# Layer 0 of a two-layer transformer kernel: the projection of the divided queries on unsplit F32 operands

## The chip, the cores and the metric

The kernel runs on all 8 NeuronCores of one Trainium2 chip, as one program on each core. A core has five engines with queues of their own: TensorE (PE, matmuls, and its weight loads PEld), VectorE (DVE), ScalarE (ACT), GpSimd (POOL) and SyncE (SP), which here issues the DMAs. They meet only in semaphores. The metric is the device time in microseconds of the slowest core.

## The reference, cut to what matters

There are two layers. Each normalizes its input `x` (2048 tokens of 256 channels) and adds an attention part and a feed-forward part to it. Layer 0 has a linear attention with 16 heads of 16 channels and a gated feed-forward of 1024 units, of which in every group of four the two largest magnitudes are kept; layer 1 has a causal softmax attention with 16 heads of 128 channels and a mixture of experts. The change is in layer 0's attention:

```
qp = elu(q) + 1                       # features of the queries
kp = elu(k) + 1
kv = einsum('bhsd,bhse->bhde', kp, v)
z  = einsum('bhsd,bhd->bhs', qp, kp.sum(axis=2))[..., None]
attn = einsum('bhsd,bhde->bhse', qp, kv) / (z + EPS)
out = attn.transpose(0, 2, 1, 3).reshape(b, s, HID)
return out @ o_w.T + o_b
x = x + attention(xn) + ffn(xn)
```

## The kernel before

**Precision.** The kernel computes in F32. Where TensorE multiplies, most operands are split into two `float32r` parts: a high part that ScalarE makes by a copy, and a low part, the rest, that VectorE or GpSimd makes by a subtraction. A product is then three matmuls (`PARTS`: high by high, high by low, low by high). Some small products are done on F32 operands as they are: `key_sum`, the bias term in `values`, `denominators`, all transposes, and in the second half `in_own_order` (line 1492), which multiplies two tiles of 128x256 by a permutation.

**Layer 0 on every core.** Each core computes layer 0 for all 2048 tokens, in four chunks of 512 (`n` = 0 to 3). First come the queries, the key features and their sums over all tokens. Then `outer_weights` multiplies the 16x16 blocks of key times value of each head by the output weights, into one PSUM bank: `mo`, 256x256. The attention's output for a chunk is then: the query features `qp`, divided by the denominator of their head and token (`broadcast` spreads the reciprocals `zr` over the channels, `divide` multiplies), times `mo`. That last product is `project`; it adds onto the PSUM banks in which `down`, the feed-forward's second product, accumulates. `second_add` then adds both to `x` in `acc`, and the second normalization and transposes (`second_turn`) follow.

**The order of the work** is written out by hand, one list for each engine, and each entry waits on semaphores. On TensorE a chunk in the loop is: `gate_up(n, 0)` to `gate_up(n, 3)`, `down(n-1, 1)`, `project(n-1)`, `gate_up(n, 4)`, `broadcast(n)`, `gate_up(n, 5)` to `gate_up(n, 7)`, `down(n, 0)`. Chunk 0's divisions are thus projected during chunk 1, and `project(3)` stands after the loop, between `down(3, 1)` and `own_queries(2)`. The three PSUM pairs of the ring (`pair_free`) are handed on: a pair waits until what was in it three entries before has been read.

On VectorE, `member(n, i)` (silu of gate times up) frees a pair; `compare`, `count` and `keep` find the two largest of four; `kept_lo(g)` makes the low parts of the kept products in four pieces, for which `down` waits; `divide(n)` comes after `member(n, 4)`. At the start of the loop VectorE's order is `keep(0)`, the reciprocal, `mo_lo`'s subtraction, `member(0, 6)`, `kept_lo(0)`, `divide(0)`, `member(0, 7)`, `compare(1)`, `count(1)`, `member(1, 0)`, `keep(1)`, `member(1, 1)`, `kept_lo(1)`, `member(1, 2)`.

On ScalarE, `silu(n, i)`, `magnitude(n, i)` and `kept_hi(g)` serve the same units, and `shares_hi(n)` (line 683) copies the high part of the divided queries into `ats[0]`, after `silu(n, 5)`. In the loop at `n` = 1 it also copies the high part of layer 1's query weights (line 770), behind `silu(1, 1)`.

On GpSimd, the queue after the weights of layer 0 is: `shares_lo(0)` (line 843); the low part of layer 1's query weights (line 881), which waits for ScalarE's line 770; `shares_lo(1)`, `output_bias(2)`, `shares_lo(2)`, `output_bias(3)`, `shares_lo(3)`; then the key weights (line 848). `output_bias(n)` (line 839) adds the output bias onto `acc` of a chunk, once the chunk was normalized the first time; `second_add(n)` waits for it.

The split parts `mos` of `mo` and `ats` of the divided queries lie in the places of weights that are no longer needed, in `w0h` (high) and `w0l` (low); that is why the profile names them so. Layer 0 and the second half are two blocks: every engine finishes the first before any begins the second.

Of the kernel before, what the change touches and what calls it, by code (L numbers as in the profile page):

```python
# [31 lines left out]
OFF_Q = 0  # L32
# [94 lines left out]
def layer0(nc, d, m, sem):  # L127
# [31 lines left out]


    zr = bkv
    mos = [x[:, OFF_Q:OFF_Q + KT * D].rearrange("p (k o) -> p k o", k=KT) for x in (wh, wl)]
    zrs = [x[:, OFF_KV:OFF_KV + CH] for x in (wh, wl)]
    ats = [x[:, OFF_KV + CH:OFF_GU].rearrange("p (k c) -> p k c", k=KT) for x in (wh, wl)]


    wqst, wqs = stg[:, 0, 0:KT * QP * P], [m[x][:].rearrange("p k x -> p (k x)") for x in ("xoh", "xol")]
# [13 lines left out]
    own_in = [sem(f"a_own_in{n}") for n in range(NCH)]  # L181
    (id_in, b_in, c_in, wq_in, causal_in, st_rdy, var_rdy, sqrt_rdy, rstd_rdy, w_hi, w_lo, wq_hi, wq_lo, wk_hi, wk_lo, set_rdy, hd_rdy, xn_rdy, bo_add,
     xT_ps, xh_rdy, xl_rdy, q_ps, nbq_rdy, minq_rdy, expq_rdy, qf_rdy, k_ps, ks_rdy, mink_rdy, expk_rdy, kf_rdy, kf_hi, kf_lo, ksum_rdy, tk_hi, tk_lo,
     kx_ps, kx_hi, kx_lo, z_ps, kz_rdy, kvT_ps, kvm_rdy, z_rdy, zr_hi, zr_lo, kv_hi, kv_lo, mo_ps, mo_hi, mo_lo,
     g_ps, gu_ps, sg_rdy, h_rdy, ab_rdy, win_rdy, cnt_rdy, hm_rdy, hs_hi, hs_lo, y_ps, y_add, zb_ps, at_rdy, at_hi, at_lo,
     st2_rdy, var2_rdy, sqrt2_rdy, rstd2_rdy, xn2_rdy, xT2_ps, xT2_hi, xT2_lo, xn_hi, xn_lo,
     lq_ps, lq_hi, lq_lo, qk_ps, qk_hi, qk_lo) = [sem("a_" + s) for s in (
         "id_in b_in c_in wq_in causal_in st_rdy var_rdy sqrt_rdy rstd_rdy w_hi w_lo wq_hi wq_lo wk_hi wk_lo set_rdy hd_rdy xn_rdy bo_add "
         "xT_ps xh_rdy xl_rdy q_ps nbq_rdy minq_rdy expq_rdy qf_rdy k_ps ks_rdy mink_rdy expk_rdy kf_rdy kf_hi kf_lo ksum_rdy tk_hi tk_lo "
         "kx_ps kx_hi kx_lo z_ps kz_rdy kvT_ps kvm_rdy z_rdy zr_hi zr_lo kv_hi kv_lo mo_ps mo_hi mo_lo "  # L190
         "g_ps gu_ps sg_rdy h_rdy ab_rdy win_rdy cnt_rdy hm_rdy hs_hi hs_lo y_ps y_add zb_ps at_rdy at_hi at_lo "
         "st2_rdy var2_rdy sqrt2_rdy rstd2_rdy xn2_rdy xT2_ps xT2_hi xT2_lo xn_hi xn_lo "
         "lq_ps lq_hi lq_lo qk_ps qk_hi qk_lo").split()]
    m["qk_hi"], m["qk_lo"], m["causal_in"] = qk_hi, qk_lo, causal_in
# [50 lines left out]
    with nc.Block() as block:  # L245
# [64 lines left out]
        def _(pe):  # L310
# [138 lines left out]
            def down(n, s):  # L449
                if s == 0:  # L450
                    if n:
                        pe.wait_ge(y_add, n)
                    else:
                        pe.wait_ge(mo_lo, 1)
                        pe.wait_ge(zr_hi, 1)
                if n == 0:
                    pe.wait_ge(w_hi, DN_PIECE + s + 1)
                    pe.wait_ge(w_lo, DN_PIECE + s + 1)
                pe.wait_ge(hs_hi, n * NI0 + 4 * s + 4)
                pe.wait_ge(hs_lo, n * NI0 + 4 * s + 4)  # L460
                for t in range(TC):
                    c = 0
                    for j in range(4):
                        for a, b in PARTS:
                            o = OFF_DN + (s * 4 + j) * D
                            e = nc.tensor.matmul(ps[:, t // 2, (t % 2) * D:(t % 2 + 1) * D], hs[a][:, j, t * P:(t + 1) * P], w[b][:, o:o + D],  # L466
                                                 start=s == 0 and t % 2 == 0 and c == 0, stop=False, skip_group_check=True)
                            c += 1
                e.then_inc(y_ps, 1)
# [12 lines left out]

            def project(n):

                pe.wait_ge(mo_lo, 1)
                pe.wait_ge(at_hi, n + 1)
                pe.wait_ge(at_lo, n + 1)
                for t in range(TC):
                    i = 0
                    for h in range(KT):  # L490
                        for a, b in PARTS:
                            e = nc.tensor.matmul(ps[:, t // 2, (t % 2) * D:(t % 2 + 1) * D], ats[a][:, h, t * P:(t + 1) * P], mos[b][:, h, :],
                                                 start=False, stop=t % 2 == 1 and i == 5, skip_group_check=True)
# [100 lines left out]
        def _(act):  # L594
# [80 lines left out]
                    act.wait_ge(xT2_ps, n * KT + k + 1)  # L675
                    nc.scalar.activation(xTh[:, k, cols(n)], ps[:, pair("turn2", n) + k, :], ACT.Copy).then_inc(xT2_hi, 1)

            def shares_hi(n):
                act.wait_ge(at_rdy, n + 1)
                if n:  # L680

                    act.wait_ge(y_ps, 3 * n)
                nc.scalar.activation(ats[0], qp[:, :, cols(n)], ACT.Copy).then_inc(at_hi, 1)

            def own_query_hi(n):
                if n == 0:
                    act.wait_ge(c_in, 64)
# [63 lines left out]
            nc.scalar.activation(zr[:], ps[:, 1, :], ACT.Identity, bias=eps[:, 0:1]).then_inc(zr_hi, 1)  # L751
            silu(0, 6)
            act.wait_ge(mo_ps, 1)
            nc.scalar.activation(mos[0].rearrange("p k o -> p (k o)"), ps[:, 0, :], ACT.Copy).then_inc(mo_hi, 1)
            act.wait_ge(z_rdy, 1)
            nc.scalar.activation(zrs[0], zr[:], ACT.Copy).then_inc(zr_hi, 1)
            weights_hi(8)
# [3 lines left out]
            silu(0, 7)  # L761
            magnitude(0, 6)
            magnitude(0, 7)
            shares_hi(0)
            for n in range(1, NCH):
                silu(n, 0)
                silu(n, 1)
                if n == 1:
                    act.wait_ge(wq_in, 16)
                    nc.scalar.activation(wqs[0], wqst, ACT.Copy).then_inc(wq_hi, 1)  # L770
                kept_hi(2 * n - 1)
                silu(n, 2)
                if n >= 2:
                    second_input_hi(n - 2)
                magnitude(n, 0)
                magnitude(n, 1)
                silu(n, 3)
                magnitude(n, 2)
                magnitude(n, 3)
                kept_hi(2 * n)  # L780
                silu(n, 4)
                silu(n, 5)
                shares_hi(n)
                silu(n, 6)
# [26 lines left out]
        def _(pool):  # L811
# [26 lines left out]
                pool.wait_ge(xn_rdy, (n + 1) * TC)  # L838
                nc.gpsimd.tensor_tensor(acc[:, tiles(n), :], acc[:, tiles(n), :], bo[:].unsqueeze(1).broadcast_to([P, TC, D]), ALU.add).then_inc(bo_add, 1)

            def shares_lo(n):
                pool.wait_ge(at_hi, n + 1)
                nc.gpsimd.tensor_tensor(ats[1], qp[:, :, cols(n)], ats[0].bitcast(F32), ALU.subtract).then_inc(at_lo, 1)

            def key_weights_lo(k):
                pool.wait_ge(wk_hi, k + 1)
                a = WK[k]
# [28 lines left out]
            pool.wait_ge(zr_hi, 2)  # L876
            nc.gpsimd.tensor_tensor(zrs[1], zr[:], zrs[0].bitcast(F32), ALU.subtract).then_inc(zr_lo, 1)
            weights_lo(8)
            shares_lo(0)
            pool.wait_ge(wq_hi, 1)  # L880
            nc.gpsimd.tensor_tensor(wqs[1], wqst, wqs[0].bitcast(F32), ALU.subtract).then_inc(wq_lo, 1)
            for n in range(1, NCH):
                shares_lo(n)
                if n + 1 < NCH:
                    output_bias(n + 1)
            key_weights_lo(0)
# [11 lines left out]
        def _(dve):  # L898
# [185 lines left out]
            for n in range(1, 3):  # L1084
# [3 lines left out]
                if n == 1:  # L1088
# [882 lines left out]
```

## Time and profile before

| | |
|---|---|
| median of 2 runs | 601.15 us (600.2 to 602.09) |
| the profiled execution's own time | 601.23 us |
| its span, slowest core | 599.3 us (cores from 590.9 to 599.3) |
| mean granted TensorE clock, by core | 0.971 to 0.978 |
| TensorE busy | 555.9 us (93%) |
| VectorE busy | 354.1 us (59%) |
| ScalarE busy | 305.7 us (51%) |
| GpSimd busy | 160.1 us (27%) |

The span runs from the first to the last instruction of a core; the profiled execution's own time is 1.9 us more. Busy times of TensorE overlap: a matmul's record lasts longer than the distance to the next one's start, so the cost of a matmul in a stream is read from the distances of the starts. The granted clock is told as a share of 2.4 GHz.

### The profile page before, as it was taken

The page shows a single profiled execution, that of the slowest core. Times are in us where ns is not written, and L with a number is a line of the kernel's source. Part 1 is how long each engine was busy: PE and PEld are TensorE (multiplying, and loading weights), DVE is VectorE, ACT ScalarE, POOL GpSimd, SP SyncE. Part 2 cuts the span into 40 slices and gives each one's busy share as a digit, 9 for nine tenths or more (in the row PEclk, how much of TensorE's full clock was granted, in tenths as well). Part 3 has the DMA queues.
Part 4 walks back from the last instruction along what each step waited for, and adds up shares of the span by engine and source line. Part 5 has one row for each costly group of instructions (what it writes and reads, how often), then busy time and mean ns, then how long its engine had stood idle before and what let it go on. Part 6 is the DMA issues. An engine that isn't in the chain of part 4 may idle for free.

```text
span 599.3 us, 9612 instructions; the slowest of 8 cores (590.9 to 599.3 us)
## 1 busy us (share of the span) xinstructions
PE 555.9 (93%) x3702; PEld 503.9 (84%) x3702; DVE 354.1 (59%) x681; ACT 305.7 (51%) x561; POOL 160.1 (27%) x88
## 2 busy tenths in 40 slices
PE   4679994999999998977999999999999999999998
PEld 3569872888888987866899899999999999999997
DVE  4955469897888979563444445545444444433544
ACT  2678743344736455463344444444445444576663
POOL 0457772303011011483002000000000000098883
PEclk9789996999999999989799999999999999999999
DMA  8411100110000000104101100000001000075872
GB/s 176 166 54 32 40 19 25 46 37 4 2 2 5 1 5 4 26 16 83 46 2 36 36 0 2 1 1 1 2 1 38 1 1 1 2 263 152 254 227 72
DMA packets 15454, 28.17 MB, mean 47 GB/s; under 512 B 2465, under 2 KB 9266, under 8 KB 15410
## 3 DMA queue, kind: packets, MB, share of 16 engines
q1 hardware_dynamic: 15410, 27.58, 16.1%
q8 instruction: 29, 0.48, 0.3%
q14 instruction: 15, 0.12, 0.1%
HBM read 27.03 MB, written 0.28 MB: 46 GB/s over the span
## 4 chain that ended last, share of the span: by engine, by line
PE 52%; DMA 1%; DVE 0%; SPq 0%; ACT 0%; issue 0%; DVEq 0%
PE ps L1423 16%; PE ps L1392 15%; PE ps L1504 6%; PE ps L1413 5%; PE ps L1514 3%; PE ps L1468 2%; PE ps L1482 2%; DMA tie<-in_tie 1%; PE ps L1431 1%; PE ps L1442 0%; PE ps L1399 0%; DVE wgl L1837 0%; PE ps L1492 0%; DVE w0l L1736 0%; ACT w0h L1580 0%
## 5 line engine op out<-in xcount | busy, mean ns | idle before, releaser
L1706 DVE TENSOR_REDUCE mx<-ps 128x1 f32<-128x1024 f32 (+7 forms) x48 | 42.5, 910 | 105.9 <-PE ps L1392 100.3
L1699 POOL TENSOR_TENSOR w0l<-stg,w0h 128x768 fp32r<-128x768 f32 (+1 forms) x19 | 38.7, 2059 | 235.9 <-ACT w0h L1607 235.8
L1423 PE MATMUL ps<-w0h 128*128 128x256 f32 x272 | 78.2, 288 | 0.0
L1423 PE MATMUL ps<-w0h,w0l 128*128 128x256 f32 x272 | 76.9, 283 | 0.0
L1423 PE MATMUL ps<-w0l,w0h 128*128 128x256 f32 x272 | 76.9, 283 | 0.0
L1580 ACT ACTIVATE w0h<-ps 128x512 fp32r<-128x512 f32 x68 | 37.3, 596 | 64.6 <-PE ps L1413 64.4
L1392 PE MATMUL ps<-xTh,qkh 128*128 128x512 f32 (+2 forms) x158 | 62.0, 392 | 0.5 <-PEq L245 0.5
L1573 ACT ACTIVATE pr<-ps,nb 128x1024 f32<-128x1024 f32 (+7 forms) x48 | 41.1, 863 | 40.5 <-DVE nb L1716 33.5
L1392 PE MATMUL ps<-xTh,qkl 128*128 128x512 f32 (+2 forms) x158 | 57.9, 367 | 0.0
L1392 PE MATMUL ps<-xTl,qkh 128*128 128x512 f32 (+2 forms) x158 | 57.9, 367 | 0.0
L1736 DVE TENSOR_TENSOR w0l<-ps,w0h 128x512 fp32r<-128x512 f32 x68 | 43.9, 685 | 15.6 <-ACT w0h L1580 15.6
L1423 PEld LDWEIGHTS ps<-w0h 128*128 128x128 f32 x272 | 52.2, 192 | 0.0
L1423 PEld LDWEIGHTS ps<-w0l,w0h 128*128 128x128 f32 x272 | 52.1, 191 | 0.0
L1423 PEld LDWEIGHTS ps<-w0h,w0l 128*128 128x128 f32 x272 | 52.0, 191 | 0.0
L445 PE MATMUL ps<-xTh,w0h 128*128 128x512 f32 x128 | 51.4, 401 | 0.0
L445 PE MATMUL ps<-xTl,w0h 128*128 128x512 f32 x128 | 50.5, 394 | 0.0
L445 PE MATMUL ps<-xTh,w0l 128*128 128x512 f32 x128 | 50.4, 393 | 0.0
L466 PE MATMUL ps<-w0h,hsh 128*128 128x256 f32 x128 | 36.3, 284 | 1.0 <-DVE hsl L994 1.0
L1413 PE MATMUL ps<-ident,pr 128*128 128x128 f32 x272 | 36.5, 277 | 0.7 <-DVE w0l L1736 0.6
L466 PE MATMUL ps<-w0l,hsh 128*128 128x256 f32 x128 | 36.2, 283 | 0.0
L466 PE MATMUL ps<-w0h,hsl 128*128 128x256 f32 x128 | 36.2, 283 | 0.0
L1413 PEld LDWEIGHTS ps<-ident,pr 128*128 128x128 f32 x272 | 32.1, 143 | 4.5 <-issue 1.3
(272 smaller groups left out, 1547.7 us busy)
## 6 DMA issues: line engine op xcount, KB each, us to landing
pr<-in_wexp SPq DMA_DIRECT2D x13, 384.0 KB, 4.9
stg<-in_wexp SPq DMA_DIRECT2D x12, 384.0 KB, 5.6
stg<-in_w SPq DMA_DIRECT2D x7, 512.0 KB, 3.7
stg<-in_wk SPq DMA_DIRECT2D x4, 512.0 KB, 4.4
stg<-in_wv SPq DMA_DIRECT2D x4, 512.0 KB, 9.9
stg<-in_wo SPq DMA_DIRECT2D x4, 512.0 KB, 3.6
acc<-in_x SPq DMA_DIRECT2D x3, 512.0 KB, 12.3
cst<-ctab SPq DMA_DIRECT2D x11, 128.0 KB, 3.6
```

The lines of the kernel that those rows point to most:

```text
L445: e = nc.tensor.matmul(ps[:, pair("gu", u) + g, :], w[a][:, o:o + P], x[b][:, k, cols(n)], start=c == 0, stop=c == 5)
L466: e = nc.tensor.matmul(ps[:, t // 2, (t % 2) * D:(t % 2 + 1) * D], hs[a][:, j, t * P:(t + 1) * P], w[b][:, o:o + D], start=s == 0 and t % ...
L1392: e = nc.tensor.matmul(flat(a, a + w), place(qk[x], j, g)[:, k, :], xT[y][:, k, tok:tok + w], start=n == 0, stop=n == 5 and not ends, skip ...
L1413: e = nc.tensor.transpose(ps[:, turned(c), k * P:(k + 1) * P], pr[i % 2][:, t * P:(t + 1) * P], ident[:])
L1423: e = nc.tensor.matmul(ps[:, 6 + u % 2, 0:D], pt[a][:, t, :], w[b][:, token_tile(t - at):token_tile(t - at) + D], start=t == at and k == 0 ...
L1504: e = nc.tensor.matmul(ps[:, bank(u), z * OWN:(z + 1) * OWN], ring[a][u % RING][:, c + k * P:c + (k + 1) * P], xo[b][:, k, :], start=i == ...
L1514: e = nc.tensor.matmul(ps[:, Y + t, 0:D], hp[a][:, u % HSLOTS, t * P:(t + 1) * P], ring[b][u % RING][:, W2:W2 + D], start=False, stop=u == ...
L1573: nc.scalar.activation(pr[i % 2][:, a:b], flat(a, b), ACT.Exp, bias=nb[:, i % 2, k:k + 1], scale=SCALE, accum_out=rs[:, i, x:x + 1]).then_ ...
L1580: nc.scalar.activation(pth[:, c * TC:(c + 1) * TC, :], ps[:, turned(c), :].rearrange("p (t x) -> p t x", x=P), ACT.Copy).then_inc(pt_hi, 1)
L1699: nc.gpsimd.tensor_tensor(b, staged(k), a.bitcast(F32), ALU.subtract).then_inc(w_lo, 1)
L1706: nc.vector.tensor_reduce(mx[:, i % 2, x:x + 1], flat(a, b), AX.X, ALU.max).then_inc(mx_rdy, 1)
L1736: nc.vector.tensor_tensor(ptl[:, c * TC:(c + 1) * TC, :], ps[:, turned(c), :].rearrange("p (t x) -> p t x", x=P), pth[:, c * TC:(c + 1) * ...
```

## The change

`mo` is copied once, as F32, into `mo32`, which lies where its high part lay; its low part is dropped. `divide` writes the divided queries as F32 into `at32`, where their high part lay, and no longer in place; it first waits until the projection of the previous chunk has read `at32` (for chunk 0, until `mo` is formed). `shares_hi` on ScalarE and `shares_lo` on GpSimd are dropped, in all four chunks. `project` multiplies the F32 operands: for each of 4 token tiles and 2 halves of the channels one matmul in place of three. The waits on `mo_lo` and on the two parts of the shares become waits on `mo_rdy` and `at_rdy`. The core of the diff:

```diff
-    mos = [x[:, OFF_Q:OFF_Q + KT * D].rearrange("p (k o) -> p k o", k=KT) for x in (wh, wl)]
+    mo32 = nc.alloc_sbuf_tensor_at("mo32", [P, KT, D], F32, offset=AT["w0h"] + OFF_Q * 4)
-    ats = [x[:, OFF_KV + CH:OFF_GU].rearrange("p (k c) -> p k c", k=KT) for x in (wh, wl)]
+    at32 = nc.alloc_sbuf_tensor_at("at32", [P, KT, CH], F32, offset=AT["w0h"] + (OFF_KV + CH) * 4)
...
             def project(n):
-                pe.wait_ge(mo_lo, 1)
-                pe.wait_ge(at_hi, n + 1)
-                pe.wait_ge(at_lo, n + 1)
+                pe.wait_ge(mo_rdy, 1)
+                pe.wait_ge(at_rdy, n + 1)
                 for t in range(TC):
-                    i = 0
                     for h in range(KT):
-                        for a, b in PARTS:
-                            e = nc.tensor.matmul(ps[:, t // 2, (t % 2) * D:(t % 2 + 1) * D], ats[a][:, h, t * P:(t + 1) * P], mos[b][:, h, :],
-                                                 start=False, stop=t % 2 == 1 and i == 5, skip_group_check=True)
-                            i += 1
+                        e = nc.tensor.matmul(ps[:, t // 2, (t % 2) * D:(t % 2 + 1) * D], at32[:, h, t * P:(t + 1) * P], mo32[:, h, :],
+                                             start=False, stop=t % 2 == 1 and h == 1, skip_group_check=True)
                 e.then_inc(y_ps, 1)
...
-            def shares_hi(n):
-                act.wait_ge(at_rdy, n + 1)
-                if n:
-                    act.wait_ge(y_ps, 3 * n)
-                nc.scalar.activation(ats[0], qp[:, :, cols(n)], ACT.Copy).then_inc(at_hi, 1)
...
-            nc.scalar.activation(mos[0].rearrange("p k o -> p (k o)"), ps[:, 0, :], ACT.Copy).then_inc(mo_hi, 1)
+            nc.scalar.activation(mo32[:].rearrange("p k o -> p (k o)"), ps[:, 0, :], ACT.Copy).then_inc(mo_rdy, 1)
...
-            def shares_lo(n):
-                pool.wait_ge(at_hi, n + 1)
-                nc.gpsimd.tensor_tensor(ats[1], qp[:, :, cols(n)], ats[0].bitcast(F32), ALU.subtract).then_inc(at_lo, 1)
...
-            shares_lo(0)
             pool.wait_ge(wq_hi, 1)
             nc.gpsimd.tensor_tensor(wqs[1], wqst, wqs[0].bitcast(F32), ALU.subtract).then_inc(wq_lo, 1)
             for n in range(1, NCH):
-                shares_lo(n)
                 if n + 1 < NCH:
                     output_bias(n + 1)
...
             def divide(n):
                 dve.wait_ge(zb_ps, n + 1)
-                a, b = qp[:, :, cols(n)], pair("bc", n)
-                nc.vector.tensor_tensor(a, a, ps[:, b:b + KT, :], ALU.mult).then_inc(at_rdy, 1)
+                if n:
+                    dve.wait_ge(y_ps, 3 * n)
+                else:
+                    dve.wait_ge(mo_ps, 1)
+                b = pair("bc", n)
+                nc.vector.tensor_tensor(at32[:], qp[:, :, cols(n)], ps[:, b:b + KT, :], ALU.mult).then_inc(at_rdy, 1)
...
-            dve.wait_ge(mo_hi, 1)
-            nc.vector.tensor_tensor(mos[1].rearrange("p k o -> p (k o)"), ps[:, 0, :], mos[0].rearrange("p k o -> p (k o)").bitcast(F32),
-                                    ALU.subtract).then_inc(mo_lo, 1)
```

## Rows read from the trace of the kernel before

**Rows 1.** The page: busy time, share and instructions by engine; the chain that ended last.
```profile
PE 555.9 (93%) x3702; PEld 503.9 (84%) x3702; DVE 354.1 (59%) x681; ACT 305.7 (51%) x561; POOL 160.1 (27%) x88
...
PE 52%; DMA 1%; DVE 0%; SPq 0%; ACT 0%; issue 0%; DVEq 0%
```
**Rows 2.** Stretch: length, busy us (instructions) by engine, granted clock, DMA share, GB/s.
```profile
129.00:149.60 20.60, 20.60 (x124) 17.95 (x123) 17.52 (x33) 9.28 (x15) 4.77 (x2) 1.00 0.01 4
```
**Rows 3.** Timeline of TensorE, `project(0)`: start, length, engine, line, operation [idle before].
```profile
129.00 0.28 PE L492 MATMUL ps<-w0h 128*128 128x256 f32 x1
...
131.88 0.40 PE L445 MATMUL ps<-xTh,w0h 128*128 128x512 f32 x1
```
**Rows 4.** Line 1492 alone (min/median/max ns), and TensorE's timeline around it.
```profile
L1492 PE MATMUL ps<-o,perm x4: 377/378/379, 547.1 to 547.7; 128*128 128x256 f32 x4
...
547.08 1.02 PE L1492 MATMUL ps<-o,perm 128*128 128x256 f32 x4
...
548.06 0.28 PE L1504 MATMUL ps<-xol,w0h 128*128 128x256 f32 x1
```
**Rows 5.** Timelines around `project(3)` and after it: TensorE, VectorE, GpSimd.
```profile
247.73 0.40 PE L516 MATMUL ps<-xTh,xoh 128*128 128x512 f32 x1
...
255.28 0.69 PE L502 MATMUL ps<-ident,acc 128*128 128x128 f32 x3 [1.52 <-DVE w0l L1034]
...
251.19 1.74 DVE L1010 TENSOR_SCALAR rstd<-mv 128x4 f32<-128x4 f32 x1
...
248.13 4.77 POOL L848 TENSOR_TENSOR w0l<-stg,w0h 128x1024 fp32r<-128x1024 f32 x2 [15.44 <-ACT w0h L702]
```
**Rows 6.** Timeline of ScalarE around the start of the loop.
```profile
107.42 1.05 ACT L683 ACTIVATE w0h<-qp 128x1024 fp32r<-128x1024 f32 x1
113.19 0.60 ACT L641 ACTIVATE sg<-ps 128x512 f32<-128x512 f32 x1 [4.72 <-PE ps L445]
...
116.41 0.62 ACT L770 ACTIVATE xoh<-stg 128x512 fp32r<-128x512 f32 x1
```
**Rows 7.** Timeline of VectorE: `mo_lo`'s subtraction and `kept_lo(0)`.
```profile
97.48 0.63 DVE L1114 TENSOR_TENSOR w0l<-ps,w0h 128x512 fp32r<-128x512 f32 x1
...
99.73 4.54 DVE L994 TENSOR_TENSOR hsl<-hh,hsh 128x512 fp32r<-128x512 f32 x4 [1.03 <-ACT hsh L660]
```
**Rows 8.** Timeline of VectorE: `compare(1)`, `keep(1)`, `kept_lo(1)`, `compare(2)`.
```profile
107.55 5.70 DVE L969 TENSOR_TENSOR win<-ab 128x1536 bf16<-128x1536 f32 x3 [0.76 <-ACT ab L651]
...
116.42 3.60 DVE L989 SCALAR_TENSOR_TENSOR hh<-cnt,hh 128x512 f32<-128x512 bf16 x4
...
120.54 2.48 DVE L994 TENSOR_TENSOR hsl<-hh,hsh 128x512 fp32r<-128x512 f32 x4
...
124.97 3.50 DVE L969 TENSOR_TENSOR win<-ab 128x1536 bf16<-128x1536 f32 x3 [0.76 <-ACT ab L651]
```
**Rows 9.** Timeline of GpSimd from the last weights of layer 0 to `output_bias(3)`.
```profile
99.54 2.37 POOL L816 TENSOR_TENSOR w0l<-stg,w0h 128x1024 fp32r<-128x1024 f32 x1
108.55 3.02 POOL L843 TENSOR_TENSOR w0l<-qp,w0h 128x1024 fp32r<-128x1024 f32 x1 [6.64 <-ACT w0h L683]
117.11 1.76 POOL L881 TENSOR_TENSOR xol<-stg,xoh 128x512 fp32r<-128x512 f32 x1 [5.54 <-ACT xoh L770]
...
141.51 2.40 POOL L839 TENSOR_TENSOR acc<-acc,bo 128x1024 f32<-128x1024 f32 x1
...
179.94 2.41 POOL L839 TENSOR_TENSOR acc<-acc,bo 128x1024 f32<-128x1024 f32 x1
```
**Rows 10.** Timeline of TensorE: the end of `gate_up(1, 3)`, the start of `down(0, 1)`.
```profile
122.29 0.39 PE L445 MATMUL ps<-xTh,w0l 128*128 128x512 f32 x1
123.17 0.36 PE L466 MATMUL ps<-w0h,hsh 128*128 128x256 f32 x1 [0.50 <-DVE hsl L994]
```
**Rows 11.** TensorE's timeline after a wait in `keys(1)`, and the stretch behind it.
```profile
36.45 0.58 PE L367 MATMUL ps<-w0h,xTh 128*128 128x256 f32 x1 [2.42 <-DVE qp L930]
...
36.40:39.60 3.20, 3.15 (x14) 3.15 (x15) 0.11 (x1) 3.17 (x5) 3.09 (x2) 0.50 0.00 0
```

More of the change, by code:

```diff
@@ L183, in layer0 @@
      xT_ps, xh_rdy, xl_rdy, q_ps, nbq_rdy, minq_rdy, expq_rdy, qf_rdy, k_ps, ks_rdy, mink_rdy, expk_rdy, kf_rdy, kf_hi, kf_lo, ksum_rdy, tk_hi, tk_lo,
-     kx_ps, kx_hi, kx_lo, z_ps, kz_rdy, kvT_ps, kvm_rdy, z_rdy, zr_hi, zr_lo, kv_hi, kv_lo, mo_ps, mo_hi, mo_lo,
-     g_ps, gu_ps, sg_rdy, h_rdy, ab_rdy, win_rdy, cnt_rdy, hm_rdy, hs_hi, hs_lo, y_ps, y_add, zb_ps, at_rdy, at_hi, at_lo,
+     kx_ps, kx_hi, kx_lo, z_ps, kz_rdy, kvT_ps, kvm_rdy, z_rdy, zr_hi, zr_lo, kv_hi, kv_lo, mo_ps, mo_rdy,
+     g_ps, gu_ps, sg_rdy, h_rdy, ab_rdy, win_rdy, cnt_rdy, hm_rdy, hs_hi, hs_lo, y_ps, y_add, zb_ps, at_rdy,
      st2_rdy, var2_rdy, sqrt2_rdy, rstd2_rdy, xn2_rdy, xT2_ps, xT2_hi, xT2_lo, xn_hi, xn_lo,
@@ L189, in layer0 @@
          "xT_ps xh_rdy xl_rdy q_ps nbq_rdy minq_rdy expq_rdy qf_rdy k_ps ks_rdy mink_rdy expk_rdy kf_rdy kf_hi kf_lo ksum_rdy tk_hi tk_lo "
-         "kx_ps kx_hi kx_lo z_ps kz_rdy kvT_ps kvm_rdy z_rdy zr_hi zr_lo kv_hi kv_lo mo_ps mo_hi mo_lo "
-         "g_ps gu_ps sg_rdy h_rdy ab_rdy win_rdy cnt_rdy hm_rdy hs_hi hs_lo y_ps y_add zb_ps at_rdy at_hi at_lo "
+         "kx_ps kx_hi kx_lo z_ps kz_rdy kvT_ps kvm_rdy z_rdy zr_hi zr_lo kv_hi kv_lo mo_ps mo_rdy "
+         "g_ps gu_ps sg_rdy h_rdy ab_rdy win_rdy cnt_rdy hm_rdy hs_hi hs_lo y_ps y_add zb_ps at_rdy "
          "st2_rdy var2_rdy sqrt2_rdy rstd2_rdy xn2_rdy xT2_ps xT2_hi xT2_lo xn_hi xn_lo "
@@ L483, in project @@
             def project(n):
-                pe.wait_ge(mo_lo, 1)
-                pe.wait_ge(at_hi, n + 1)
-                pe.wait_ge(at_lo, n + 1)
+                pe.wait_ge(mo_rdy, 1)
+                pe.wait_ge(at_rdy, n + 1)
                 for t in range(TC):
-                    i = 0
                     for h in range(KT):
-                        for a, b in PARTS:
-                            e = nc.tensor.matmul(ps[:, t // 2, (t % 2) * D:(t % 2 + 1) * D], ats[a][:, h, t * P:(t + 1) * P], mos[b][:, h, :],
-                                                 start=False, stop=t % 2 == 1 and i == 5, skip_group_check=True)
-                            i += 1
+                        e = nc.tensor.matmul(ps[:, t // 2, (t % 2) * D:(t % 2 + 1) * D], at32[:, h, t * P:(t + 1) * P], mo32[:, h, :],
+                                             start=False, stop=t % 2 == 1 and h == 1, skip_group_check=True)
                 e.then_inc(y_ps, 1)
@@ L763, in _ @@
             magnitude(0, 7)
-            shares_hi(0)
             for n in range(1, NCH):
@@ L782, in _ @@
                 silu(n, 5)
-                shares_hi(n)
                 silu(n, 6)
```

## The prediction

> **What bounds the kernel now.** I read the busy shares first: TensorE is busy for 93% of the span, 555.9 of 599.3 us, and the chain that ended last is mostly TensorE [rows 1]. A share is only an average, so I then asked for the stage in which the edited code runs. Between 129.0 and 149.6 us TensorE is busy for all of 20.60 us at full clock, while VectorE has 17.52, ScalarE 9.28 and GpSimd 4.77 [rows 2]. So in the gate/up/down loop of layer 0, work taken from ScalarE and GpSimd buys nothing by itself; a TensorE microsecond added there is paid, and one in which TensorE is kept waiting too. What shifts TensorE there shifts everything after it, because the two halves of the kernel are separate blocks that all engines leave together.
>
> **The projection on TensorE.** Before, one chunk's projection is 24 matmuls, from the start at 129.00 to the next work at 131.88: 2.88 us, a step of 0.120 each [rows 3]. The price of an unsplit F32 matmul of the same shape (128x128 stationary, 256 columns) is in the trace: `in_own_order` writes two of them, and the trace has four records of line 1492, so each F32 matmul becomes two records. The first starts at 547.08, the four last 1.02 us together and 0.378 each (start of the last: 547.08 + 1.02 - 0.38 = 547.72), so the step is 0.64 / 3 = 0.213 us. The cross-check: from 547.08 to the regularly spaced split matmul at 548.06 are 0.98 us, less one split step of 0.12, over four: 0.215 [rows 4]. Eight F32 matmuls are 16 records: 16 x 0.213 = 3.41 us against 2.88. **A third of the matmuls, and 0.53 us more per chunk.** Bounds: the split step of 0.120 per record gives 1.92 (-0.96 a chunk); records that don't overlap at all, 0.378 each, give 6.0 (+3.2). I take the measured step, as the shape is the same.
>
> The Trainium skill, "FP8 and Floating Point Precision", TensorE Precision Notes, says a true FP32 product takes four passes through the array; two records at twice the split stream's time, as here, agree with it. The skill's "Perfetto Trace Analysis", Engine Utilization, halves the output rate for FP32_LOW_HIGH; read per matmul of the program that would speak for this change, and it is a rival below.
>
> Three of the four projections stand in the full loop: 3 x 0.53 = +1.6 us. The fourth ends at 247.73, in the tail. What follows it there: VectorE adds, makes statistics, and then its tiny `rstd` operation (128x4) at 251.19 takes 1.74 us, because GpSimd has run two key-weight subtractions from 248.13 for 4.77 us, to 252.90 [rows 5]. Those were started by `down(3, 1)`, before the projection. TensorE itself waits 1.52 us at 255.28 for what follows from that. Half a microsecond more in the projection disappears in these two waits: 0 (bound 0.53).
>
> **What is removed on ScalarE, VectorE and GpSimd.** ScalarE's `shares_hi` (four of 1.05 us): the next thing ScalarE did after the first was wait 4.72 us for TensorE, at 113.19 [rows 6]; worth 0 as long as such waits are there, at most 1.05 otherwise (`silu` and the copies behind it would then be late next). VectorE's `mo_lo` (0.63 us): VectorE then waits 1.03 us for ScalarE at 99.73 [rows 7]; 0, because the wait takes its place. `shares_lo(0)` on GpSimd is different: it holds VectorE up. `compare(1)` at 107.55 takes 5.70 us where the same three instructions take 3.50 at 124.97, and beside it GpSimd's `shares_lo(0)` at 108.55 takes 3.02, where its entries of the same size take 2.40 at 141.51 [rows 8, 9]. Likewise the four pieces of `kept_lo(0)` take 4.54 instead of the 2.48 at 120.54 while GpSimd runs 2.37 us from 99.54, and `keep(1)` at 116.42 takes 3.60 beside GpSimd's 117.11 entry [rows 7 to 9]. Two readers of SBUF on these two engines exclude each other, instruction by instruction, and GpSimd gets its turn at VectorE's next instruction border. So VectorE gains 2.2 us at `compare(1)`. Only 0.50 of that is worth anything: TensorE's wait for `kept_lo(1)` at 123.17 [rows 10].
>
> **What is rewritten.** `mo` is still one ScalarE copy of 512 columns and the division still one VectorE product of 1024, with another target: 0 (the same sizes). The division's new wait (the previous projection done, or `mo` formed) holds nothing: it stood behind `broadcast(n)`, which TensorE runs after that projection, and for chunk 0 after `outer_weights`. Were it late, `member(n, 5)` and the pair after it would be. TensorE's waits for the high and low shares become one for the division, which VectorE made in the chunk before: 0.
>
> **What is moved: the output bias.** GpSimd's queue was `shares_lo(1)`, `output_bias(2)`, `shares_lo(2)`, `output_bias(3)`. The shares waited for chunk 1's and 2's divisions and so held the bias additions back to 141.51 and 179.94, where they took 2.40 and 2.41 [rows 9]. Without the shares nothing holds them (their inputs are long there): both follow directly on the query-weight subtraction, which starts at 117.11 behind ScalarE's copy at 116.41 [rows 6, 9]. They are 128x1024 additions of two SBUF operands, just what blocks VectorE, and they land on `kept_lo(1)`, for which TensorE already waits.
>
> New order on VectorE: `compare(1)` ends at 111.0, the counts at 113.6 (today they and one `member` of some 0.6 us fill the time from 113.25 to 116.42 [rows 8]), `member(1, 0)` then waits for the up product, six matmuls behind the gate product that `silu` read at 113.19 [rows 6], to about 114.5, `keep(1)` runs 115.1 to 117.6, `member(1, 1)` to 118.2. GpSimd's query-weight subtraction ends about 118.8. `kept_lo(1)`'s four pieces (2.48 together) want to start at 118.2; they get 0.6 of waiting for that, and two bias additions of 2.4 slip in at their borders: 118.2 + 0.6 + 4.8 + 2.5 = 126.1. TensorE is ready for `down(0, 1)` at 122.7 (its last gate/up record starts at 122.29 and lasts 0.39) and went on at 123.17 before [rows 10]. **It now goes on at about 126.2: +3.0 us**, and the 0.50 gain is gone too. Bounds: -0.5 if VectorE isn't held at all, +3.6 if a further piece is held. Later work isn't hurt again: VectorE runs 3.0 us later than before and TensorE at least as much, with the same distances between them.
>
> **The clock.** A TensorE idle time of 3.5 us is new. The nearest row: after 2.42 us idle, TensorE started at 36.45, and the granted clock from 36.40 to 39.60 was 0.50, the lower of its two levels (1.2 of 2.4 GHz): 3.2 us at half, worth 1.6 us [rows 11]. After 0.50 us idle nothing of the kind. The new wait is longer than that nearest one, so I count it: +1.6 (bounds 0 and 1.6; a second fall from shifted waits in the tail would be another 1.6).
>
> **The sum.** +1.6 (three projections) + 3.0 (late `kept_lo(1)`) + 1.6 (clock) = +6.2 us. The profiled execution took 601.2 us (span 599.3 and 1.9 around it), the median of the runs is 601.15: no correction. **Forecast 607.4 us**, +1.0%.
>
> **The rivals.**
> - *No clock fall.* As above without the last term: 605.8. For it: a granted clock that stays through a wait, as it did at 0.50 us.
> - *The bias additions don't hold VectorE up.* If GpSimd has to wait for VectorE's whole run of pieces, `kept_lo(1)` ends near 120.8, the 0.50 wait goes, and only the matmuls remain: 601.2 + 1.6 - 0.5 = 602.3. For it: at 141.51 and 179.94 they ran in 2.40. Against it: all three overlaps named above have VectorE held.
> - *An F32 matmul costs what one split matmul costs* (the other side). Place: the four projections. Price: 8 x 0.12 = 0.96 a chunk, -1.92, three times -5.8; with +4.6 for wait and clock, 600.0 us, not slower. It decides once a projection is under 1.35 us (2.88 - 4.6 / 3). Against it: the 0.213 step per record and two records per matmul [rows 4]. At one record's price per matmul, 8 x 0.213 = 1.70 us, it is 601.2 + 4.6 - 3.5 = 602.3. The halved rate of the skill's "Perfetto Trace Analysis", taken per matmul, is this last case.
> - *The lateness grows.* A held `member` or `compare` delays a later gate/up pair as well, or a second clock fall comes: 609 and more.
>
> **How the numbers follow.** Forecast 0.50; no clock fall 0.17; bias harmless 0.20; cheap F32 0.04, at half rate 0.03; growth 0.06. The two first hold 0.67, so the range reaches down to the third case, 602.3, and up to forecast plus one more fall and 0.6 of bound: **602 to 610**. 2% is 12 us, about what a measurement here tells from no change. Nothing above reaches 613, and 589 would need cheap F32 and luck: faster 0.01, same 0.96, slower 0.03.
>
> **What would show it.** In the changed profile: 16 records per projection at a step of 0.21 (wrong at 0.12 or 8 records); GpSimd's two bias additions back to back near 119 to 125; `kept_lo(1)` pieces of over 2 us; TensorE waiting about 3.5 us for VectorE before `down(0, 1)`, then a granted clock of 0.5 for some 3 us; in the tail the same start of TensorE after the 1.5 us wait, counted from `down(3, 1)`. A TensorE wait of under 0.5 us there would refute the main term.

## The result

The changed kernel took 608.28 us (median of 11 runs, 605.55 to 623.4), the kernel before 601.85 (10 runs). In some executions of any of these kernels the cores of one die show a lower granted clock and the time is longer (the 623.4 us here); ratios and mean spans leave them out. The ratio is 1.0112, with a 95% interval of 1.0089 to 1.0135: slower by 1.1%. The forecast was 607.4, in a range of 602 to 610. A third of the matmuls of one product, and less work on three other engines, made the kernel slower.

The profiled execution took 606.84 us, with a span of 605.1 us on core 0. The page's first part, busy time and instructions by engine, answers to [rows 1]:

```profile
PE 558.6 (92%) x3670; PEld 504.9 (83%) x3670; DVE 354.0 (59%) x680; ACT 300.9 (50%) x557; POOL 150.3 (25%) x84
```

ScalarE does 4.8 us less and GpSimd 9.8 us less, as intended. TensorE has 32 records fewer, not the 64 that eight records in place of 24, four times, would give: a projection went from 24 to 16. Its busy time rose from 555.9 to 558.6 all the same.

**The projection.** Line 489 is the F32 projection. The timeline of TensorE (start, length, operation) of `project(0)` and the work that follows it:

```profile
134.22 3.62 PE L489 MATMUL ps<-mo,at 128*128 128x256 f32 x16
...
137.49 0.58 PE L445 MATMUL ps<-xTh,w0h 128*128 128x512 f32 x1
...
140.53 0.50 PE L480 MATMUL ps<-w0h,hdb 32*128 32x512 f32 x1
```

and the line's summary (min/median/max in ns):

```profile
L489 PE MATMUL ps<-mo,at x64: 377/379/381, 134.2 to 255.8; 128*128 128x256 f32 x64
```

Eight matmuls are 16 records of 0.379 us each. The last starts at 134.22 + 3.62 - 0.38 = 137.46, so the step is 3.24 / 15 = 0.216 us. From the start of the projection to the start of the next `broadcast` are 6.31 us, where it was 5.72 (2.88 of it the projection, [rows 3]): +0.59 a chunk.

**The bias additions and `kept_lo(1)`.** GpSimd's timeline, answering to [rows 9]:

```profile
100.37 2.36 POOL L803 TENSOR_TENSOR w0l<-stg,w0h 128x1024 fp32r<-128x1024 f32 x1
118.37 1.76 POOL L863 TENSOR_TENSOR xol<-stg,xoh 128x512 fp32r<-128x512 f32 x1 [15.64 <-ACT xoh L758]
120.08 5.61 POOL L826 TENSOR_TENSOR acc<-acc,bo 128x1024 f32<-128x1024 f32 x2
```

VectorE's timeline of the same stretch, answering to [rows 8]: `compare(1)`, `keep(1)`, `kept_lo(1)`, `compare(2)`:

```profile
108.83 3.50 DVE L950 TENSOR_TENSOR win<-ab 128x1536 bf16<-128x1536 f32 x3 [0.76 <-ACT ab L647]
...
116.48 2.49 DVE L970 SCALAR_TENSOR_TENSOR hh<-cnt,hh 128x512 f32<-128x512 bf16 x4
...
119.48 7.36 DVE L975 TENSOR_TENSOR hsl<-hh,hsh 128x512 fp32r<-128x512 f32 x4
...
128.80 3.50 DVE L950 TENSOR_TENSOR win<-ab 128x1536 bf16<-128x1536 f32 x3 [0.76 <-ACT ab L647]
```

`compare(1)` is back at 3.50 us, from 5.70, because `shares_lo(0)` is gone. Both additions now run from 120.08, and the four subtractions of `kept_lo(1)` take 7.36 us, from 2.48. TensorE, answering to [rows 10]:

```profile
112.87 0.40 PE L445 MATMUL ps<-xTh,w0h 128*128 128x512 f32 x1
...
126.99 0.55 PE L466 MATMUL ps<-w0h,hsh 128*128 128x256 f32 x1 [3.05 <-DVE hsl L975]
```

It waits 3.05 us, where it waited 0.50. The four pieces of `kept_lo(1)` one by one show what held each:

```profile
119.48 1.19 DVE L975 TENSOR_TENSOR hsl<-hh,hsh 128x512 fp32r<-128x512 f32 x1
...
120.60 2.89 DVE L975 TENSOR_TENSOR hsl<-hh,hsh 128x512 fp32r<-128x512 f32 x1
...
123.41 2.83 DVE L975 TENSOR_TENSOR hsl<-hh,hsh 128x512 fp32r<-128x512 f32 x1
...
126.17 0.68 DVE L975 TENSOR_TENSOR hsl<-hh,hsh 128x512 fp32r<-128x512 f32 x1
```

A free piece takes 0.68 us. The first lost 0.5 us while GpSimd was still in the query weights' subtraction (to 120.13), the second and the third lost 2.2 us each, one to each bias addition. Together that is 4.9 us.

The stretches behind that wait (length, busy us and instructions of PE, PEld, DVE, ACT, POOL, granted clock, DMA share, GB/s):

```profile
124.00:127.00 3.00, 0.01 (x1) 0.04 (x1) 3.00 (x3) 0.00 (x0) 1.69 (x1) 0.96 0.00 0
127.00:130.40 3.40, 3.40 (x17) 3.40 (x18) 2.64 (x3) 1.23 (x2) 0.00 (x0) 0.53 0.01 2
130.40:134.20 3.80, 3.80 (x34) 3.80 (x33) 3.73 (x6) 0.00 (x0) 0.00 (x0) 1.00 0.00 0
```

After the wait the granted clock is 0.53, about the lower level, for 3.4 us: 17 matmuls in 3.4 us, then 34 in 3.8 us.

**Where the time went, on all cores.** Cores differ in when their loop begins, so I compare stretches between starts on TensorE, as means over the eight cores of a profiled execution, in us. The projection column is `project(0)` and what stands between it and `broadcast(1)`: a gate/up pair, but for the last row, where the pair stands elsewhere. "Block" is from `down(0, 0)` to layer 1's first scores after the block's end. The last column is another measure, from all runs and not from one: the mean span of the eight cores, averaged over the runs of the kernel. Its standard error is 0.2 to 0.3 us (0.6 for the bias early, which has four runs).

| kernel | `down(0,0)` to `down(0,1)` | `down(0,1)` | projection and next pair | `project(3)` to `second_turn(3)` | block | mean span |
|---|---|---|---|---|---|---|
| before | 17.33 | 5.82 | 5.71 | 10.44 | 167.57 | 594.9 |
| changed | 19.90 | 7.36 | 6.30 | 10.41 | 173.15 | 600.9 |
| bias held back | 16.71 | 5.75 | 6.30 | 10.43 | 168.30 | 596.6 |
| before, bias early | 21.10 | 8.22 | 5.72 | 10.44 | 173.84 | 602.5 |
| F32 matmuls alone | 17.33 | 5.83 | 6.30 | 10.43 | 169.06 | 596.7 |
| wait filled | 19.93 | 5.82 | 3.56 | 10.44 | 169.20 | 598.0 |

Changed less before: +2.57 for the wait, +1.54 for the clock behind it, three times +0.59, and -0.03 at the last projection. That is 5.85 of the block's 5.58; the rest is +0.57 late in the loop and -0.85 in the tail. There the falls of the clock come in another place than before. In both kernels TensorE waits 2.1 us before `key_fold(0)`, near the loop's end. In the kernel before, the granted clock fell behind it on one core of eight, in the changed kernel on seven. In the tail it is the other way round: from `second_turn(3)` to the block's last group of matmuls six cores took 16.2 to 16.5 us before, and five take 13.3 to 13.4 in the changed kernel. A longer wait at the block's end takes part of that back. Two stretches of the same length behind the wait of 2.1 us, the kernel before (core 7, no fall) and the changed one (core 0):

```profile
236.00:238.00 2.00, 2.00 (x19) 2.00 (x18) 2.00 (x4) 0.26 (x1) 0.00 (x0) 1.00 0.00 0
...
244.00:246.00 2.00, 2.00 (x11) 2.00 (x11) 2.00 (x5) 0.00 (x0) 0.00 (x0) 0.50 0.00 0
```

Why it falls on one core and not on the other, after the same wait, stays open. The whole difference is 6.4 us in the medians and 6.0 us in the mean spans.

### The profile page after: what moved, and what is told of

The parts are those of the page before. It is cut to its first block, busy times and chain, and to the rows that moved or that the text cites. A ratio compares the mean times of both kernels' runs of the same rounds, so it can differ in the third digit from the quotient of the medians.

```text
span 605.1 us, 9540 instructions; the slowest of 8 cores (596.2 to 605.1 us)
## 1 busy us (share of the span) xinstructions
PE 558.6 (92%) x3670; PEld 504.9 (83%) x3670; DVE 354.0 (59%) x680; ACT 300.9 (50%) x557; POOL 150.3 (25%) x84
## 4 chain that ended last, share of the span: by engine, by line
PE 49%; DMA 2%; POOL 1%; ACT 0%; DVE 0%; SPq 0%; issue 0%; DVEq 0%; POOLq 0%
PE ps L1405 16%; PE ps L1374 15%; PE ps L1486 6%; PE ps L1395 5%; PE ps L1496 3%; PE ps L1464 1%; DMA tie<-in_tie 1%; PE ps L1413 1%; DMA pr<-in_wexp 1%; POOL w0l L1681 1%; PE ps L1450 1%; PE ps L1381 0%; ACT w0h L1589 0%; PE ps L1424 0%; DVE wgl L1819 0%
## 5 line engine op out<-in xcount | busy, mean ns | idle before, releaser
L1718 DVE TENSOR_TENSOR w0l<-ps,w0h 128x512 fp32r<-128x512 f32 x68 | 43.8, 684 | 13.8 <-ACT w0h L1562 13.8
L831 POOL TENSOR_TENSOR w0l<-stg,w0h 128x1024 fp32r<-128x1024 f32 x4 | 10.1, 2537 | 130.0 <-ACT w0h L691 130.0
L945 DVE TENSOR_TENSOR hh<-sg,ps 128x512 f32<-128x512 f32 x32 | 21.7, 683 | 26.5 <-ACT sg L637 16.4
```

What stands on the lines that cost most here:

```text
L945: nc.vector.tensor_tensor(hh[i // 4][:, i % 4, :], sg[:, i % 2, :], ps[:, pair("gu", u) + 1, :], ALU.mult).then_inc(h_rdy, 1)
L1718: nc.vector.tensor_tensor(ptl[:, c * TC:(c + 1) * TC, :], ps[:, turned(c), :].rearrange("p (t x) -> p t x", x=P), pth[:, c * TC:(c + 1) * ...
```

## The experiments

**The bias additions put back** (`e1_hold`):

```diff
             for n in range(1, NCH):
                 if n + 1 < NCH:
+                    pool.wait_ge(at_rdy, n + 1)
                     output_bias(n + 1)
```

> The changed kernel with one edit: GpSimd waits for the division of chunk n before output_bias(n + 1), so that both bias additions go back to about where they were. My theory (moved bias additions + F32 matmuls + clock): kept_lo(1) takes 2.5 us instead of 7.4, TensorE waits at most 0.1 us before down(0, 1) (start to start from down(0, 0) 16.8 us; before 17.3, changed 19.9), no fall of the clock in down(0, 1) (5.8 us, changed 7.2), the projections keep their 0.59 us each: about 603 us, ratio 1.002. Rival (the matmuls carry the whole loss, the bias is harmless): the time stays at 608, ratio 1.011.

Measured: ratio 1.0043 (1.0018 to 1.0068), 605.03 us median. GpSimd's and TensorE's timelines of core 4:

```profile
118.80 1.76 POOL L863 TENSOR_TENSOR xol<-stg,xoh 128x512 fp32r<-128x512 f32 x1 [16.26 <-ACT xoh L758]
138.82 2.41 POOL L826 TENSOR_TENSOR acc<-acc,bo 128x1024 f32<-128x1024 f32 x1 [18.26 <-DVE at L1013]
...
113.30 0.40 PE L445 MATMUL ps<-xTh,w0h 128*128 128x512 f32 x1
...
124.20 0.28 PE L466 MATMUL ps<-w0h,hsh 128*128 128x256 f32 x1
129.96 3.62 PE L489 MATMUL ps<-mo,at 128*128 128x256 f32 x16
```

With both additions away from `kept_lo(1)`, TensorE has no wait at all before `down(0, 1)`, which runs 5.76 us at full clock. One edit on GpSimd, an engine that is busy for a quarter of the span, gives back 4.9 us of the block's 5.6. The projections keep their 6.31. The rival "harmless bias" falls. The ratio's interval only just reaches down to my 1.002. The block says +0.73 us against the kernel before, the mean span +1.7; three projections at 0.59 less the 0.6 us gained before `down(0, 1)` would be +1.2.

**The bias additions early in the kernel before** (`e2_early`): the change's side effect alone.

```diff
-            for n in range(1, NCH):
-                shares_lo(n)
-                if n + 1 < NCH:
-                    output_bias(n + 1)
+            for n in range(1, NCH - 1):
+                output_bias(n + 1)
+            for n in range(1, NCH):
+                shares_lo(n)
```

> The kernel before with one edit: GpSimd's two additions output_bias(2) and output_bias(3) right behind the query weights' low part, all matmuls split as before. My theory: they hold VectorE's keep(1) and kept_lo(1); as shares_lo(0) still delays compare(1), kept_lo(1) ends 4.3 us later than before, TensorE waits some 4.8 us before down(0, 1) and runs it at the low clock (+1.4): about 607.5 us, ratio 1.0095. Rival (the matmuls carry the loss): 602, ratio 1.000.

Measured: ratio 1.0136 (1.0106 to 1.0166), more than the change itself, without a single F32 projection. Timelines of VectorE, GpSimd and TensorE, core 3:

```profile
117.78 5.80 DVE L989 SCALAR_TENSOR_TENSOR hh<-cnt,hh 128x512 f32<-128x512 bf16 x4
...
124.10 4.06 DVE L994 TENSOR_TENSOR hsl<-hh,hsh 128x512 fp32r<-128x512 f32 x4
...
120.18 5.63 POOL L839 TENSOR_TENSOR acc<-acc,bo 128x1024 f32<-128x1024 f32 x2
...
128.31 0.55 PE L466 MATMUL ps<-w0h,hsh 128*128 128x256 f32 x1 [4.28 <-DVE hsl L994]
```

As `shares_lo(0)` still delays `compare(1)`, one addition falls on `keep(1)` (5.80, where it took 3.60) and the end of the other on `kept_lo(1)` (4.06, from 2.48). TensorE waits 4.28 us (I had 4.8). The clock term was undersized: `down(0, 1)` took 8.22 us on the mean, +2.40, not +1.4. Behind this longer wait more of `down(0, 1)` ran at the low level.

**The F32 matmuls alone** (`e3_f32only`): ScalarE's and GpSimd's share entries are back as work nobody needs.

```diff
...
+            def shares_hi(n):
+                act.wait_ge(at_rdy, n + 1)
+                if n:
+                    act.wait_ge(at_lo, n)
+                nc.scalar.activation(spare, at32[:], ACT.Copy).then_inc(at_hi, 1)
...
+            def shares_lo(n):
+                pool.wait_ge(at_hi, n + 1)
+                nc.gpsimd.tensor_tensor(spare, at32[:], spare.bitcast(F32), ALU.subtract).then_inc(at_lo, 1)
...
```

> The changed kernel, with ScalarE's and GpSimd's share entries put back in their places as work that nobody on TensorE waits for (they copy at32 to a spare place and subtract there). So only the matmuls, mo's low part and the place of the division differ from before. My theory: start to start from down(0, 0) to down(0, 1) is back at 17.3 us, down(0, 1) at 5.8, each of the first three projections with the pair after it at 6.31 instead of 5.72: +1.8, about 603.6 us, ratio 1.003. Rival (freed ScalarE and GpSimd time is worth something): slower than that, as the work is back.

Measured: ratio 1.0017 (0.9998 to 1.0036), 603.53 us. GpSimd's and TensorE's timelines of core 2:

```profile
143.69 2.39 POOL L837 TENSOR_TENSOR acc<-acc,bo 128x1024 f32<-128x1024 f32 x1
...
124.76 0.36 PE L469 MATMUL ps<-w0h,hsh 128*128 128x256 f32 x1 [0.51 <-DVE hsl L992]
```

The first of the two additions is back behind `shares_lo(1)`, and everything up to the projection is as before: 17.33 and 5.83 us. The projections, with the pair after each, cost 6.30. The ratio alone is not told from 1; the stretches and the mean span (+1.8 us, three times 0.59) show the matmuls' part. Useless work on ScalarE and GpSimd thus made the changed kernel faster by nearly 5 us, because its place in GpSimd's queue holds the bias additions back. The rival, that the freed time is worth something, falls; nor is anything left, within 0.3 us, for `mo`'s low part, which stays dropped here.

**The wait filled** (`e4_fill`):

```diff
                 gate_up(n, 3)
+                if n == 1:
+                    gate_up(n, 4)
                 down(n - 1, 1)
                 project(n - 1)
-                gate_up(n, 4)
+                if n > 1:
+                    gate_up(n, 4)
```

> The changed kernel with gate_up(1, 4) put ahead of down(0, 1) on TensorE, so that 2.84 us of needed work stand in the place of the wait; the bias additions stay early and kept_lo(1) stays at 7.4 us. My theory: the wait shrinks from 3.05 to 0.2 us and the clock doesn't fall, down(0, 1) takes 5.8 us instead of 7.2: 2.8 + 1.4 less than the changed kernel, about 604 us, ratio 1.004. Rival (the clock falls whatever the wait, from the F32 records or from the phase): down(0, 1) stays at 7.2 and the time at 605.5.

Measured: ratio 1.0056 (1.003 to 1.0082), 605.31 us. VectorE's and TensorE's timelines of core 4:

```profile
120.26 7.41 DVE L978 TENSOR_TENSOR hsl<-hh,hsh 128x512 fp32r<-128x512 f32 x4
...
127.81 0.36 PE L466 MATMUL ps<-w0h,hsh 128*128 128x256 f32 x1 [0.38 <-DVE hsl L978]
...
133.64 3.62 PE L489 MATMUL ps<-mo,at 128*128 128x256 f32 x16
```

And the stretch around them, with the columns of the stretches above (granted clock after POOL):

```profile
120.00:134.00 14.00, 13.62 (x83) 12.01 (x82) 13.21 (x12) 4.50 (x9) 6.51 (x3) 1.00 0.13 39
```

`kept_lo(1)` still takes 7.41 us, but TensorE waits only 0.38 us, its clock stays at 1.00 through the stretch, and `down(0, 1)` takes 5.83. So the low clock in `down(0, 1)` came from the wait, on all eight cores, not from the F32 records or the phase. The time itself would not have shown this: 605.31 us is where the rival had it (605.5), not my 604. Against the changed kernel the block gave back 3.95 us and the mean span 2.9, where the filled wait and the clock together are 4.3. Most of the missing 1.4 us lies outside the block, and its cause stays open.

**How much of the last projection is hidden** (`e5_double3`):

```diff
-                    for h in range(KT):
+                    for h in range(KT) if n < 3 else (0, 0, 1, 1):
...
```

> The changed kernel with the projection of chunk 3 alone issued twice over (16 F32 matmuls; its part of the output is then added twice). It measures how much of that projection is hidden. My theory: from the start of project(3) to second_turn(3) TensorE has 1.16 us of waiting to give and VectorE's chain about as much, so 3.4 us more cost 2.2 to 2.3 there: 12.6 to 12.7 us in place of 10.41. Rival (the stretch was the same for another reason, project(3) is on the path in full): 13.8 us.

Measured: 13.50 us from `project(3)` to `second_turn(3)`, +3.09 for some 3.45 us of added matmuls (a single run, 611.07 us). Neither theory had that, though the rival's 13.8 is nearer than my 12.6 to 12.7. VectorE's and GpSimd's timelines, core 4:

```profile
257.58 1.22 DVE L981 TENSOR_TENSOR acc<-acc,ps 128x1024 f32<-128x1024 f32 x1 [3.79 <-PE ps L489]
...
260.69 1.24 DVE L991 TENSOR_SCALAR rstd<-mv 128x4 f32<-128x4 f32 x1
...
258.39 1.04 POOL L835 CAST w0h<-acc 128x1024 fp32r<-128x1024 f32 x1
259.50 2.40 POOL L837 TENSOR_TENSOR w0l<-acc,w0h 128x1024 fp32r<-128x1024 f32 x1
```

The tiny `rstd` operation no longer overlaps the key weights' subtractions [rows 5], but it takes 1.24 us all the same: GpSimd's next subtraction is in its way.

**The same, with that subtraction held** (`e9_double3_hold`):

```diff
             pool.wait_ge(y_ps, 3 * NCH)
+            pool.wait_ge(var2_rdy, NCH)
             normed(0)
```

> The kernel with chunk 3's projection doubled (its part of the output is added twice), and GpSimd's normed(0) held until VectorE has written rstd of chunk 3. In the doubled kernel the stretch from project(3) to second_turn(3) took 13.50 us on the mean of the cores, 0.8 more than I had expected, and VectorE's rstd still took 1.24 us. New theory: GpSimd's next subtraction, the one in normed(0), takes the place of the key weights' in holding rstd; held back, rstd takes 0.2 us and the stretch 12.6 to 12.7 us, bound by TensorE. Rival (VectorE's chain is longer for another reason, such as the DMA of the own rows): 13.5 us as it was.

Measured: 12.94 us (a single run, 609.84 us). Timelines of core 7:

```profile
263.23 0.17 DVE L992 TENSOR_SCALAR rstd<-mv 128x4 f32<-128x4 f32 x1
...
263.52 1.04 POOL L835 CAST w0h<-acc 128x1024 fp32r<-128x1024 f32 x1 [2.54 <-issue]
...
265.95 0.50 PE L498 MATMUL ps<-ident,acc 128*128 128x128 f32 x2 [0.24 <-DVE w0l L1020]
```

`rstd` is down to 0.17 us, so the holder was found; two thirds of the unexplained 0.8 us went with it (13.50 to 12.94 us). TensorE still waits 0.24 us for VectorE's chain, which I had taken to be shorter.

**Better orders for the kernel before.** The traces show TensorE's longest wait of this stretch, 6.7 us before `broadcast(0)`, behind VectorE's `keep(0)` and the reciprocal:

```profile
99.72 0.76 PE L480 MATMUL ps<-w0h,hdb 32*128 32x512 f32 x1 [6.74 <-POOL w0l L877]
```

First the reciprocal ahead of `keep(0)` (`e6_recip`):

```diff
-            keep(0)
             dve.wait_ge(zr_hi, 1)
             nc.vector.reciprocal(zr[:], zr[:]).then_inc(z_rdy, 1)
+            keep(0)
```

> The kernel before with one edit on VectorE: the reciprocal of the denominators (3.35 us) ahead of keep(0) (2.5 us) instead of behind it; everything else, the split projection too, as before. Expected: broadcast(0), for which TensorE waited 6.7 us, starts 2.4 us earlier, down(0, 0) too; about 599.5 us, ratio 0.996. Rival (keep(0) and so kept_hi(0) and kept_lo(0) become the late ones, GpSimd's subtractions hold keep(0)): down(0, 0) waits for kept_lo(0) and less than 1 us is left.

Measured: ratio 0.9973 (0.9941 to 1.0004): not told from 1, but the interval holds my 0.996 too. The mean span, which varies less than the slowest core, fell by 1.5 us (593.6 against 595.2, standard error 0.3), where I had 2.4. `keep(0)` was held in its turn, as the rival had it:

```profile
89.54 3.35 DVE L1111 RECIPROCAL bkv<-bkv 128x512 f32<-128x512 f32 x1
92.80 5.69 DVE L989 SCALAR_TENSOR_TENSOR hh<-cnt,hh 128x512 f32<-128x512 bf16 x4
```

Then also `shares_lo(0)` behind `kept_lo(1)` (`e7_recip_late`):

```diff
-            shares_lo(0)
             pool.wait_ge(wq_hi, 1)
             nc.gpsimd.tensor_tensor(wqs[1], wqst, wqs[0].bitcast(F32), ALU.subtract).then_inc(wq_lo, 1)
+            pool.wait_ge(hs_lo, NI0)
+            shares_lo(0)
```

> As the kernel with the early reciprocal, and GpSimd's shares_lo(0) moved behind kept_lo(1), where VectorE doesn't contend for SBUF with anything TensorE waits for soon; chunk 0's projection needs it only 6 us later. Expected: compare(1) back at 3.5 us, no wait before down(0, 1) (down(0, 0) to down(0, 1) 16.8 us instead of 17.3), so 0.5 less than with the early reciprocal alone, ratio 0.995. Rival: shares_lo(0) comes too late for project(0) or holds compare(2), and the 0.5 is lost again.

Measured: ratio 0.9982 (0.9952 to 1.0012), again not told from 1; but `down(0, 0)` to `down(0, 1)` is 16.78 us on the mean, from 17.72 with the early reciprocal alone, so the wait is gone as expected. The mean span, 593.5 us, does not show this gain apart from the one before it.

Last, both of these, with GpSimd's last low weights behind `kept_lo(0)` and `gate_up(0, 7)` in TensorE's wait (`e8_order`):

```diff
+            pool.wait_ge(hs_lo, 4)
             weights_lo(8)
...
-            broadcast(0)
             gate_up(0, 7)
+            broadcast(0)
             down(0, 0)
...
-            ("gu", 2), ("k", 3), ("gu", 3), ("gu", 4), ("gu", 5), ("gu", 6), ("bc", 0), ("gu", 7)]
+            ("gu", 2), ("k", 3), ("gu", 3), ("gu", 4), ("gu", 5), ("gu", 6), ("gu", 7), ("bc", 0)]
```

> The kernel before, split projection and all, with orders changed only: the reciprocal ahead of keep(0); shares_lo(0) behind kept_lo(1); GpSimd's last low weights of layer 0 behind kept_lo(0), so that they don't hold keep(0), as they did with the early reciprocal (5.69 us instead of 2.5); and gate_up(0, 7) ahead of broadcast(0) on TensorE, in the wait. Expected: down(0, 0) starts when kept_lo(0) is done, some 4.5 us earlier than before, and no wait before down(0, 1): about 597 us, ratio 0.992. Rival (the next wait takes its place): ratio 0.997 as with the early reciprocal alone.

Measured: 599.43 us, ratio 0.9944 (0.9914 to 0.9974), faster than both kernels, by 0.6% against the one before and with the split projection. I had expected 0.992, which the interval just holds; the mean span fell by 2.9 us (591.9 against 594.9), where I had some 5. TensorE, core 6:

```profile
97.85 0.46 PE L480 MATMUL ps<-w0h,hdb 32*128 32x512 f32 x1 [1.84 <-POOL w0l L877]
102.61 0.55 PE L466 MATMUL ps<-w0h,hsh 128*128 128x256 f32 x1 [3.60 <-DVE hsl L996]
110.88 0.40 PE L445 MATMUL ps<-xTh,w0h 128*128 128x512 f32 x1
```

What stands in the way is a new wait of 3.60 us for `kept_lo(0)`, and `down(0, 0)` behind it takes 8.27 us instead of 5.76 (7.2 to 8.4 over the cores), much of it at a low clock.

## Why the prediction was right, and where its sizes were off

- **The projection.** Two records a matmul, as forecast. The step was 0.216 us, not 0.213, and with the border to the next work a chunk paid 0.59 us, not 0.53: +1.8 for three, where the sum had +1.6. Shown by the F32 matmuls alone. Two records are 0.432 us, 3.6 times the 0.12 us of a split matmul (2.88 / 24, [rows 3]). The Trainium skill's "FP8 and Floating Point Precision" (TensorE Precision Notes) gives a true FP32 product four passes through the array. An estimate from that, four times 0.12, is 0.48 us; the measured 0.432 us comes near it.
- **The fourth projection, 0.** 10.41 us against 10.44: hidden. But the doubled kernel shows that I had the reserve behind it too large: 0.35 us of 3.45 were hidden there, not the 1.2 that I expected of it. The argument named GpSimd's subtractions and did not ask which GpSimd entry would come next.
- **What is removed.** ScalarE's 4.8 us and `mo_lo` were worth nothing that a run here could show; `compare(1)` went from 5.70 to 3.50 us, as said.
- **What is moved.** The step that decides: `kept_lo(1)` took 7.36 us, the wait is 3.05 us for a forecast 3.5, and `down(0, 1)` went on 2.57 us later, where the sum had 3.0. The working had the query weights' subtraction hold a piece for 0.6 us and the additions for 4.8; they held it for 0.5 and 4.4. Both sides of it are shown: taken out of the changed kernel the loss goes, put into the kernel before it comes. `kept_lo(1)`'s four pieces lost 7.36 - 2.48 = 4.9 us, nearly all of it to the two additions of 2.4. By the Trainium skill ("SBUF — State Buffer", SBUF: two separate sides), of a VectorE operation with two SBUF inputs and a GpSimd operation that reads SBUF, the one that starts first has a shared port pair for its whole instruction, and the other is blocked. The trace agrees: the second and third piece took 2.89 and 2.83 us, a free one 0.68.
- **The clock.** +1.6 in the sum, +1.54 measured on the mean of the cores (down to 1.2 and up to 2.7 on single ones). Shown by filling the wait. The working put the second fall at a bound of another 1.6; what it lacked is that falls elsewhere both come and go when the timing shifts: +0.57 late in the loop, -0.85 in the tail. That these nearly cancel is luck.
- **The sum**, +6.2 us, met a difference of 6.4 in the medians, 6.0 in the mean spans and 5.6 in the block's means over one profiled execution each. The projections were sized 0.2 low, the late `kept_lo(1)` 0.4 high and the clock 0.1 high, so the sum is nearer than its largest miss. Of the 0.9 us between the forecast 607.4 and the measured 608.28, 0.7 is that the kernel before now has a median of 601.85 and not 601.15.

## What to carry to other kernels

Work that is dropped from a queue also stops holding back what stood behind it: list the entries that will now run earlier, when, and what they share with the engine that is waited for. Before trading three split matmuls for one F32 matmul, read an F32 matmul's distance of starts from the trace; at 256 columns it costs 3.6 split ones here, so in a stretch where TensorE is the limit the trade is a loss. A new wait on TensorE costs its length and can cost clock right behind it: on the mean of the cores 1.5 us behind 3.05 and 2.4 behind 4.28. Filling such a wait with needed work, as was done here with a gate/up pair, kept the clock at 1.00.

## What the runs showed of the hardware

- A VectorE instruction on 128x4 elements took 1.24 to 1.74 us when GpSimd was in a 128x1024 subtraction of two SBUF operands, and 0.17 us when it wasn't. A product with one operand in PSUM was not held. VectorE's timeline of the kernel before shows one that ran wholly beside GpSimd's bias addition, which went from 141.51 for 2.40 us [rows 9]; it took 0.69 us, as one at 144.39 did when that addition was over:

```profile
141.67 0.69 DVE L964 TENSOR_TENSOR hh<-sg,ps 128x512 f32<-128x512 f32 x1 [0.90 <-PE ps L445]
...
144.39 0.69 DVE L964 TENSOR_TENSOR hh<-sg,ps 128x512 f32<-128x512 f32 x1
```

- In a run of VectorE instructions with two SBUF operands, GpSimd's waiting entry got its turn at the next instruction border each time: the two additions together took 5.61 us instead of 4.8, and VectorE lost 4.4 us to them.
- The low clock after one and the same wait had different lengths on the cores of one execution: `down(0, 1)` took from 7.06 to 8.47 us for a wait of about 3.05 us, and 8.04 to 8.55 us for one of about 4.28 us. After a wait of 2.1 us the clock fell on one core of eight in one kernel, and on seven of eight in the other.
